# Expert tiles in order of completion, loaded early, and a tile's second weight table copied by DMA

### Which function is being tuned?

```python
h = layernorm(x) * (1 + ca) + sa
x = x + ga * attn(h)            # scan: M = 0.99*M + v.T @ k / b ; r = q @ M.T
h = layernorm(x) * (1 + cb) + sb
# experts
topk_probs, topk_idx = top_k(softmax(h @ Wg + bg), 2)      # 8 experts, 2 chosen
weights = one_hot(topk_idx) weighted by topk_probs / sum(topk_probs)
y = gelu(h @ W1[e] + b1[e]) @ W2[e] + b2[e]                # 128 -> 512 -> 128
x = x + gb * sum_e weights[e] * y[e]
```

### What was edited?

The table counts, after each of the 16 groups, how many whole tiles each expert has, and orders the tiles by the group that completes them; the partly filled ones come last. A tile's load waits only for the scatters of as many groups as surely hold it (`whole_after`), and tiles are loaded into memory of their own (`arena`), no longer into the `rows` buffers. The weight splits move into groups 2 to 15 of the attention stage, and the padding rows are written between the loads of tiles 8 to 15. `W2s` is copied from the resident table by a DMA of 512 KB issued on SyncE's queue four tiles behind the loads.

```diff
+W2LAG = 4
+NSEG = (NG + 1) * NE
-        hT = sb("hT", [P, BC * P])
-        qT = sb("qT", [MEM, 2, BC * P])
-        kS = sb("kS", [P, 2, BC, MEM])
+        arena = sb("arena", [P, 4 * BC * P + 2 * BC * MEM])
...
-        tin = rows[:].rearrange("p r k c w -> p (r k c) w")[:, 0:2 * SLOTS, :]
-        tin = tin.rearrange("p (s h) w -> p s h w", h=2)
+        tin = arena[:, 0:2 * SLOTS * ROWW].rearrange("p (s h w) -> p s h w", h=2, w=ROWW)
...
+        def splits(w):
+            return {2: (0, 1), 3: (2, 3)}.get(w, (w,) if 4 <= w < NG else ())
...
-            put_pads(sp, range(0, NE // 2))
             sp.wait_ge(S["table_ready"], 2)
-            sp.wait_ge(S["pads_in"], 16 * (NE + 1))
-            for s in range(RB):
-                sp.wait_ge(rows_out[s], rows_sent(s, NG))
+            def whole_after(count):
+                return 4 * BC * count * P // 2 // TR - (NE - 1) if count < NG else NTILE
+            stored = [0]
+            def copy_w2(j):
+                b = j.n % 2
+                if j.n >= 2:
+                    sp.wait_ge(S["y_ps"], j.n - 1)
+                settle(sp)
+                e = sp.value_load(tile_exp[0:1, j.n:j.n + 1], min_val=0, max_val=NE - 1)
+                sp.dma_start(W2s[:, b].bitcast(F32), W2hl[:, bass.ds(e * FB, FB), :].bitcast(F32)).then_inc(
+                    S[f"w2_copied{b}"], 16)
             def load_tile(j):
+                while whole_after(stored[0]) <= j.n:
+                    buffer = stored[0] % RB
+                    stored[0] += 1
+                    sp.wait_ge(rows_out[buffer], rows_sent(buffer, stored[0]))
+                if SLOTS <= j.n < SLOTS + NE:
+                    put_pads(sp, (j.n - SLOTS,))
+                if j.n == whole_after(NG - 1):
+                    sp.wait_ge(S["pads_in"], 16 * (NE + 1))
                 at_least(sp, S["th_ps"], j.n - SLOTS + 1)
...
-            run_steps(sp, NTILE, SLOTS, load_tile)
+            def feed(n):
+                j = n.back(W2LAG)
+                if j.exists(NTILE):
+                    copy_w2(j)
+                if n.exists(NTILE):
+                    load_tile(n)
+            sp.wait_ge(S["split_lo"], 2 * NE)
+            straight(NTILE + W2LAG, SLOTS, feed)
...
                 if has(l):
                     transposed2(l)
+                for i in splits(w):
+                    split_high(i)
                 if has(w):
                     queries_keys(w)
...
+                for i in splits(w):
+                    split_low(i)
                 if has(l):
                     kl = best_two(l)
...
-            cnt = bank[7][:, 0:NE]
+            cnt = bank[7][:, 0:NG * NE].rearrange("p (g e) -> p g e", e=NE)
...
+            then(dve.tensor_copy(whole[:, 1:, :], whole_i))
+            then(dve.tensor_tensor(jump.rearrange("p (g e) -> p g e", e=NE), whole[:, 1:, :], whole[:, 0:NG + 1, :],
+                                   ALU.subtract))
+            then(dve.tensor_tensor_scan(upto, square[:, 2 * P:2 * P + 1].broadcast_to((P, NSEG)), jump, 0.0,
+                                        ALU.mult, ALU.add))
...
             def tile(n):
-                j = n.back(1)
-                b = j.place % 2
-                if j.exists(NTILE):
-                    at_least(dve, S["y_ps"], j.n - 1)
-                    dve.tensor_copy(W2s[:, b], W2hl[:, bass.ds(expert.pop(j.n) * FB, FB), :]).then_inc(
-                        S["w2_copied"], 1)
...
-                    pe.wait_ge(S["w2_copied"], j.n + 1)
+                    pe.wait_ge(S[f"w2_copied{j.n % 2}"], 16 * (j.n // 2 + 1))
```

More of the change, by code:

```diff
@@ L165, in build @@
         wmS = X[:, 6 * BC:6 * BC + 6, :].rearrange("p c d -> p (c d)")
-        hT = sb("hT", [P, BC * P])
-        qT = sb("qT", [MEM, 2, BC * P])
-        kS = sb("kS", [P, 2, BC, MEM])
+        arena = sb("arena", [P, 4 * BC * P + 2 * BC * MEM])
+        hT, h2T = arena[:, 0:BC * P], arena[:, BC * P:2 * BC * P]
+        qT = arena[0:MEM, 2 * BC * P:4 * BC * P].rearrange("p (b t) -> p b t", b=2)
+        kS = arena[:, 4 * BC * P:].rearrange("p (b c e) -> p b c e", b=2, c=BC)
         aS = sb("aS", [P, BC, P])
@@ L175, in build @@
         rows = sb("rows", [P, RB, 2, BC, ROWW])
-        h2T = sb("h2T", [P, BC * P])
         b1S, b2S = h2T[0:NE * FB, 0:D], h2T[0:NE, D:2 * D]
@@ L179, in build @@
         oh = sb("oh", [P, 2, BC, NE])
-        T = sb("T", [P, 2, BC + 1, NE], BF16)
+        T = sb("T", [P, NG + 1, BC + 1, NE], BF16)
         baseb = sb("baseb", [P, NE], BF16)
@@ L186, in build @@
         padpos = sb("padpos", [P, NE], I32)
-        cnt_i = sb("cnt_i", [P, NE], I32)
-        tiles_f = sb("tiles_f", [P, 3, NE])
-        beyond = sb("beyond", [P, 2, NE])
         tab = sb("tab", [P, 2])
@@ L202, in build, with scratch @@
         g = stage[:, 0].rearrange("p (b f) -> p b f", b=2)
+        def scratch(i, n):
+            return stage[:, 1, i * 2 * P:i * 2 * P + n]
+        whole_i = scratch(0, NSEG).bitcast(I32).rearrange("p (g e) -> p g e", e=NE)
+        whole = scratch(1, NSEG + NE).rearrange("p (g e) -> p g e", e=NE)
+        upto, first_row, jump = scratch(2, NSEG), scratch(3, NSEG + 1), scratch(4, NSEG)
+        beyond = stage[:, 1, 5 * 2 * P:5 * 2 * P + 2 * NSEG].rearrange("p (i k) -> p i k", i=2)
+        seg_i = scratch(7, 2).bitcast(I32)
         gh = sb("gh", [P, 2, FB * TR], F32R)
@@ L218, in build @@
             "shift_ready", "cleared", "setup_done", "split_hi", "split_lo", "zeroed",
-            "b_ps", "w1_copied", "w2_copied", "yT_ready", "yt_ps",
+            "b_ps", "w1_copied", "w2_copied0", "w2_copied1", "yT_ready", "yt_ps",
             "ln_var", "ln_sd", "ln_ready", "z1", "z2", "h_ready", "hT_ps", "hT_ready", "qk_ps", "v_ps",
@@ L342, in load_tile @@
                 settle(sp)
-                row = sp.value_load(tile_row[0:1, bass.ds(j.n, 1)], min_val=0, max_val=PAD_ROW)
+                row = sp.value_load(tile_row[0:1, j.n:j.n + 1], min_val=0, max_val=PAD_ROW)
                 sp.dma_start(tin[:, j.place], tile_rows(row)).then_inc(tile_in[j.place], 16)
-            run_steps(sp, NTILE, SLOTS, load_tile)
+            def feed(n):
[6 more added lines that the diff above has]
+            straight(NTILE + W2LAG, SLOTS, feed)
             for s in range(YSLOTS):
@@ L437, in transposed @@
                 at_least(act, S["v_ps"], g)
-                act.activation(hT[:], bank[0][:], ACT.Copy).then_inc(S["hT_ready"], 1)
+                act.activation(hT, bank[0][:], ACT.Copy).then_inc(S["hT_ready"], 1)
             def queries_keys(g):
@@ L463, in transposed2 @@
                 at_least(act, S["lg_ps"], p)
-                act.activation(h2T[:], bank[5][:], ACT.Copy).then_inc(S["h2T_ready"], 1)
+                act.activation(h2T, bank[5][:], ACT.Copy).then_inc(S["h2T_ready"], 1)
             def values(g):
@@ L493, in second_norm, with split_high @@
                 normalize(m, 1, rows[:, m % RB, 0, :, 0:D], "z2")
-            def split_w1(i):
-                act.wait_ge(S[f"w1_in{i}"], 16)
-                for e in range(i * NE // 2, (i + 1) * NE // 2):
+            def split_high(i):
+                e = i % NE
+                if i < NE:
+                    act.wait_ge(S[f"w1_in{e // (NE // 2)}"], 16)
                     act.activation(W1hl[:, e, 0], W1hl[:, e, 1].bitcast(F32), ACT.Copy).then_inc(S["split_hi"], 1)
-            def split_w2(i):
-                act.wait_ge(S[f"w2_in{i}"], 16)
-                for e in range(i * NE // 2, (i + 1) * NE // 2):
+                else:
+                    act.wait_ge(S[f"w2_in{e // (NE // 2)}"], 16)
                     part = W2hl[:, e * FB:(e + 1) * FB]
@@ L533, in _ @@
                     first_norm(f)
[L535 to L538, removed]
             act.wait_ge(S["exp_in"], 1)
@@ L543, in _ @@
             act.activation(rs[:, 0, 0, 0:1], mv[:, 0, 1:2], ACT.Gelu)
-            put_pads(act, range(NE // 2, NE))
             def tile(n):
@@ L694, in taken, with split_low @@
                 after(c)
-                dve.tensor_tensor(T[:, l % 2, 0:BC, :], oh[:, 0], oh[:, 1], ALU.add).then_inc(S["t_ready"], 1)
+                dve.tensor_tensor(T[:, l, 0:BC, :], oh[:, 0], oh[:, 1], ALU.add).then_inc(S["t_ready"], 1)
             def counted(l):
-                b = l % 2
                 dve.wait_ge(S["t_ready"], l + 1)
-                at_least(dve, S["cum_ready"], l)
                 with nc.allow_low_precision(reason="counts of at most one per chunk, up to 64: exact"):
-                    dve.tensor_reduce(T[:, 1 - b, BC, :], T[:, b].rearrange("p c e -> p e c"), AX_X,
+                    dve.tensor_reduce(T[:, l + 1, BC, :], T[:, l].rearrange("p c e -> p e c"), AX_X,
                                       ALU.add).then_inc(S["cum_ready"], 1)
+            def split_low(i):
+                dve.wait_ge(S["split_hi"], i + 1)
+                e = i % NE
+                if i < NE:
+                    dve.tensor_tensor(W1hl[:, e, 1], W1hl[:, e, 1].bitcast(F32), W1hl[:, e, 0].bitcast(F32),
```

(48 more changed lines are left out.)

### Where does the old version spend its time?

How to read it: one execution, slowest core, us unless ns; L and a number is a source line. 1 busy time by engine, 2 the same in 40 slices (tenths; PEclk the granted TensorE clock), 3 DMA queues, 4 the chain that set the end, 5 groups by cost and what they waited for, 6 DMA issues and landing times.

```text
span 519.9 us, 11448 instructions
## 1 busy us (share of the span) xinstructions
PE 406.6 (78%) x3127; PEld 363.3 (70%) x3127; DVE 415.1 (80%) x1343; ACT 397.0 (76%) x956; POOL 303.3 (58%) x294
## 2 busy tenths in 40 slices
PE   3699999999999730029999999999999999991000
PEld 2367777777777620029999999999999999991000
DVE  5548988988988847227999999999999999980694
ACT  3358788788787664008999999999999999991761
POOL 0000777777777777721555565565666656886474
PEclk9969999999999955559999999999999999997555
DMA  4964111111111114131222223322222222210998
GB/s 125 320 156 118 49 53 49 47 54 49 48 53 48 55 52 135 52 83 28 73 85 80 80 82 83 85 79 77 77 76 70 79 76 77 78 45 26 390 347 231
DMA packets 56169, 50.32 MB, mean 97 GB/s; under 512 B 8441, under 2 KB 45733, under 8 KB 56112
## 3 DMA queue, kind: packets, MB, share of 16 engines
q1 hardware_dynamic: 45616, 31.68, 21.9%
q0 software_dynamic: 8640, 17.06, 9.7%
q10 hardware_dynamic: 1856, 0.90, 0.7%
HBM read 27.16 MB, written 23.37 MB: 97 GB/s over the span
## 4 chain that ended last, share of the span: by engine, by line
PE 39%; ACT 20%; issue 15%; POOL 14%; DVE 7%; DMA 2%; ACTq 0%; POOLq 0%; DVEq 0%; SPq 0%
POOL routed L389 13%; ACT stage L554 12%; PE bank L1154 5%; ACT att L565 4%; DVE bank L938 3%; PE bank L1158 3%; PE bank L1005 3%; PE kv L1021 3%; PE bank L1065 2%; PE bank L1045 2%; PE bank L1056 2%; ACT hn L572 2%; PE bank L981 2%; PE kv L1141 2%; PE kv L1143 2%
## 5 line engine op out<-in xcount | busy, mean ns | idle before, releaser
L398 POOL DMA_INDIRECT y_rows<-hn,rows x142 | 147.6, 1039 | 106.3 <-ACT hn L572 83.3
L389 POOL DMA_INDIRECT routed<-rows,pos x128 | 134.6, 1051 | 88.1 <-DVE pos L730 49.4
L907 DVE TENSOR_TENSOR gl<-stage,gh 128x1024 fp32r<-128x1024 f32 x71 | 86.6, 1219 | 4.4 <-ACT gh L559 4.3
L554 ACT ACTIVATE stage<-kv,bs 128x256 f32<-128x256 f32 x144 | 56.6, 475 | 34.3 <-PE kv L1143 33.8
L1154 PE MATMUL bank<-gh,W2s 128*128 128x256 f32 x568 | 79.8, 282 | 1.3 <-ACT hn L572 1.2
L559 ACT ACTIVATE gh<-stage 128x1024 fp32r<-128x1024 f32 x71 | 75.4, 1061 | 2.2
L1154 PEld LDWEIGHTS bank<-gh,W2s 128*128 128x128 f32 x568 | 73.0, 189 | 1.6 <-issue 1.6
L900 DVE CAST W2s<-W2hl 128x1024 fp32r x71 | 49.3, 694 | 9.5 <-PE bank L1158 0.5
L554 ACT ACTIVATE stage<-bank,bs 128x256 f32<-128x256 f32 x140 | 54.9, 476 | 0.6
L1129 PE MATMUL bank<-square,rows 128*128 128x128 f32 x142 | 27.9, 279 | 32.4 <-DMA rows<-routed 32.4
L917 DVE CAST W1s<-W1hl 128x1024 fp32r x71 | 48.6, 685 | 0.6 <-issue 0.6
(11 more groups left out here) (177 smaller groups left out, 1036.3 us busy)
## 6 DMA issues: line engine op xcount, KB each, us to landing
rows<-routed SPq DMA_DIRECT2D x71, 132.0 KB
X<-in_L_attn_x SPq DMA_DIRECT2D x64, 64.0 KB, 2.2
rows<-y_rows SPq DMA_DIRECT2D x8, 512.0 KB, 7.1
stage<-y_rows SPq DMA_DIRECT2D x8, 512.0 KB, 7.2
out<-X SPq DMA_DIRECT2D x12, 256.0 KB, 6.5
y_rows<-hn,rows POOLq DMA_INDIRECT x142
W1hl<-in_L_ffn_W SPq DMA_DIRECT2D x2, 1024.0 KB, 6.7
routed<-rows,pos POOLq DMA_INDIRECT x128, 2.3
```

Source lines behind the costliest of these rows:

```text
L389: pool.indirect_dma_start(routed, bass.IndirectOffsetOnAxis(pos[:, n % RB, k * BC + j:k * BC + j + 1], 0), rows[:, n % RB, k, j, :], None) ...
L398: pool.indirect_dma_start(y_rows, bass.IndirectOffsetOnAxis(tin[:, j.place, h, D:D + 1].bitcast(I32), 0), ysb[:, j.place % YSLOTS, h, :], ...
L554: act.activation(g[:, b, f * TR:(f + 1) * TR], bank[2 + 2 * b + f // 2][:, f % 2 * TR:(f % 2 + 1) * TR], ACT.Gelu, bias=bs[:, j.place % 4, ...
L907: dve.tensor_tensor(gl[:, b, :], g[:, b, :], gh[:, b, :].bitcast(F32), ALU.subtract).then_inc(S["gl_ready"], 1)
```

### What were the times without the change?

| what | before |
|---|---|
| median of 3 runs (range) | 519.61 us (518.8 to 520.64) |
| profiled execution: its own time, its span | 522.14 us, 519.9 us |
| TensorE busy, 12 to 180 us (attention stage) | 157.52 of 168 us, granted clock 0.97 |
| TensorE busy, 180 to 230 us | 6.52 of 50 us, granted clock 0.51 |
| TensorE busy, 230 to 470 us (expert stage) | 237.09 of 240 us, granted clock 0.99 |
| DMA engines' busy share, 230 to 470 us | 0.27, 75 GB/s |
| waits in the attention stage: ScalarE for the queries' product (L446) | 12.5 us, 16 times |
| waits in the attention stage: VectorE for the router's product (L679) | 15.6 us, 14 times |
| split of one 128x512 weight table, ScalarE (L499) and VectorE (L878) | 615 ns and 690 ns |
| copy of `W2s` by VectorE (L900) | 71 times 694 ns |

### What did the forecast say?

The prediction took TensorE to stand idle until GpSimd's last scatter let the first tile load, then to be busy throughout the expert stage. Sum: 519.6 - 26.5 + 2 + 3 + 3, about 501 us, range 491 to 517 us.

### What happened to the run time?

New time over old: 1.0085, so slower.

The kernel after the change has a median of 524.15 us over 13 runs; the kernel before has 519.61 us. The ratio is 1.0085 with a 95% interval of 1.0053 to 1.0117: slower by 0.9%. The profiled execution after took 523.53 us, its span is 521.7 us.

The account below looks back on a forecast made before the run.

Parts of the forecast that it names:

- The early start: Start of expert stage: first tile load no longer waits for GpSimd's last scatter; first transpose near 202 us, 26.5 us gained.
- The splits moved into the attention stage: Attention stage: weight splits of 0.6 to 0.7 us each placed in ScalarE and VectorE waits; perhaps 2 us shows.
- GpSimd's late stores: Early expert stage: GpSimd scatters until about 224.5 us, then stores; with four output slots the fifth tile waits about 3 us.
- The copy by DMA: Expert stage: 512 KB copy of W2s takes about 4.3 us, must land within 5.0 us; late ones cost perhaps 3 us.
- The rival named in the forecast: Expert stage: copy sharing queues takes 6 us, 0.5 us times 71 tiles lost, 533 us; chance of slower 0.09.
- Removing VectorE's copy: Expert stage: VectorE's copy was hidden, TensorE being busy 237 of 240 us, so removing it gains nothing there.

### Why was the prediction wrong?

The forecast was 501 us, faster; measured were 524.15 us, 0.9% slower than 519.61 us. The main cause is the copy of the second weight table by DMA: with that copy alone put back on VectorE the kernel took 503.68 us, 20.5 us less, which is all of the gain and more. One copy in four from tile 14 on came late: it was held in SyncE's queue behind a tile load that waits for a store, and the time left did not cover its transfer; with the loads three tiles ahead of the copies instead of four the kernel took 508.17 us.

- **The early start: right.** 26.5 us were forecast; the first transpose came 25.5 us earlier (203.29 for 228.83 us).
- **The splits moved into the attention stage: right, and cheaper.** 2 us were forecast. The last group's router result was read at 191.80 us instead of 191.62 us, so 0.2 us showed; the splits fit into the waits.
- **GpSimd's late stores: the mechanism was half seen, the size was off.** The forecast counted the output slots and gave 3 us; ScalarE did wait 3.2 us for one. But the store also frees the input slot that the load of tile 8 needs. With the copy on VectorE the scatters ended at 227.7 us instead of the 224.5 us of the forecast, the first tile's stores follow them, and that load was issued at 232.90 us; the products of one tile started 12.66 us after those of the tile before it instead of 3.3 us, 9.3 us too long.
- **The copy by DMA: this is the step that failed.** The forecast said that the DMA may start when the second product of the tile two back has ended, must land within 5.0 us, takes about 4.3 us and fits narrowly, at a cost of 3 us. The limit was right, and 4.3 us was more than a typical transfer takes: over tiles 14 to 69 the copies landed 3.0 us after their issue (median), though some took up to 5.1 us. What was put at nothing is the time between permission and issue. SyncE itself needs about 0.8 us (its wait, the loading of the expert's number, the issue), and in the changed kernel it was also held by the load ahead, which waited for the store of the tile eight back (38.3 us in 35 waits) and was issued only then. The 14 late copies of tiles 14 to 69 were issued 1.7 us after the product's end and landed 4.0 us later (medians), and 1.7 + 4.0 us is over 5.0 us. With three tiles ahead SyncE's waits for stores fell to 7.5 us in 4 and the time from permission to issue to 0.9 us, the transfers stayed at 3.0 us, and what the tiles from 14 on take beyond 3.31 us each fell from 14 us to 1 us. With half the bytes in each copy and the old queue the kernel took 510.82 us, so the margin could be won on either side. On the kernel before, the copy by DMA alone gave 535.43 us against 519.35 us: the loss doesn't need the early start. The other terms close the sum: with 25.5, 0.2 and 9.3 us as measured and nothing for the copy, 519.6 - 25.5 + 0.2 + 9.3 is 503.6 us, and with the copy on VectorE 503.68 us were measured. So the copy's term, 3 us in the forecast, was 20.5 us.
- **The rest of the copy's 20 us** lies in tiles 5 to 13: they lose 15 us in the kernel after and 10 us with the copy on VectorE. There SyncE's queue holds three DMAs for each tile (load, copy, padding). The timeline of the kernel after shows one round:

```profile
238.93 0.50 SPq L358 DMA_DIRECT2D W2s<-W2hl  x1
...
240.27 0.41 SPq L293 DMA_DIRECT2D routed<-padrow  x1
...
241.87 0.38 SPq L376 DMA_DIRECT2D arena<-routed  x1
...
243.04 0.53 SPq L358 DMA_DIRECT2D W2s<-W2hl  x1
```

  A round takes 4.1 us while a tile needs 3.3 us. With three tiles ahead this remains (six spacings of 3.9 to 4.5 us there). It takes padding and copy together: with the padding but the copy on VectorE only one of these tiles' spacings after the long one is above 3.4 us (3.69 us), and with the copy but no padding beside it these tiles lose 2 us. No run moved the padding within the changed kernel.
- **The rival named in the forecast** (the copy takes 6 us because it shares the queues, 533 us) had the right place and the wrong reason: in the kernel after the transfers had a median of 3.0 us and stayed below 5.2 us, though the DMA engines' busy share went from 0.27 to about 0.65; it is the hold before the issue that brings the late copies to 5.3 to 6.6 us from permission to landing.

Removing VectorE's copy was forecast to gain nothing in the stage, and so it was: with that copy put back in the changed kernel, TensorE was busy for all of 330 to 430 us.

The Trainium skill, page "DMA: Bandwidth & Descriptors", section "Anatomy of one DMA — SWDGE (gpsimd) path", says that DMA engines do not wait on semaphores and that any such wait happens on the issuing sequencer before dispatch. This trace agrees: the 38.3 us for the stores are idle time of SyncE, and whatever it was to issue next waited with it.

The Trainium skill, page "SBUF — State Buffer", section "The DMA setup-cost knee", fits a transfer by 2 us plus its bytes at 436 GB/s; for 512 KB that is an estimate of 3.2 us. This trace agrees for a typical copy: beside loads and stores the 56 copies of tiles 14 to 69 took a median of 3.0 us from issue to landing. It differs for the slow ones, up to 5.1 us, on which the time of this kernel hangs; there the measurement decides.

### What carries over to other kernels?

A copy that VectorE does in time, off the critical path, gains nothing from moving to a DMA, and takes on a deadline: count permission, the wait for everything ahead in the issuing queue, the issue and the transfer against it, and take the slow transfers, not the typical one (here up to 5.1 us against 3.0 us). On a queue that works in order, put a request with a short deadline ahead of one that may wait for a slow release, or let the other run fewer steps ahead, but not so few that it comes late itself (two tiles ahead cost 10%, three gained 2.6%, four lost 0.9%). When a stage starts earlier, list every buffer that its first rounds need back, input slots as well as output slots, and who frees them.

### What was not expected of the hardware?

- SyncE takes about 0.8 us, with nothing in the way (medians of 0.8 and 0.9 us with two and three tiles ahead), from the end of a product to the issue of a DMA whose address comes out of a table in SBUF; three such DMAs a tile take 4.1 us, though their issue instructions take only 0.4 to 0.5 us each.
- Some of GpSimd's last scatters became longer once tiles ran beside them, 1.7 to 2.2 us instead of 0.96 us for every second one after about 217 us, and the last one ended at 227.9 us instead of 224.2 us. It was so with the copy on VectorE too. What lengthens them was not tried.
